# Second self attention with two PSUM banks per batch and chains behind their evictions; mixture gates on one partition per batch

## The diff under test

In the mixture the logits of all four batches are made by one product for each half of the channels and stand on four partitions with 8 experts each, instead of on one partition with 32; the selection runs on these four rows. Ahead of the product that spreads the gates, they are multiplied by a part of the identity, so that partition b holds batch b's gates in its own 8 columns.

In the self attention every batch has two banks of its own, so the waits of TensorE for evictions go. Batches 2 and 3 are taken right ahead of their own chains instead of one chain earlier. The turn, the lift by ScalarE and the product with the output weights are done for each tile of two batches.

```diff
@@ -1839,9 +1839,10 @@
         nc, X, bank = self.nc, self.X, self.bank
         G = B * E0
         wa, wb, wr = self.wa0, self.wb0, self.wr0
-        logits = self.small[0:1, 0:G].rearrange("p (g e) -> p g e", g=B)
-        gates = self.small[0:1, G:2 * G].rearrange("p (g e) -> p g e", g=B)
-        exps = self.small[0:1, 2 * G:4 * G].rearrange("p (r g e) -> p r g e", r=2, g=B)
+        logits = self.small[0:B, 0:E0].unsqueeze(1)
+        gates = self.small[0:B, G:G + E0].unsqueeze(1)
+        exps = self.small[0:B, 2 * G:2 * G + 2 * E0].rearrange("p (r g e) -> p r g e", r=2, g=1)
+        apart = self.small[0:B, 3 * G:4 * G].rearrange("p (g e) -> p g e", g=B)
         gvec = self.small[:, 4 * G:4 * G + B * KR].rearrange("p (b k) -> p b k", b=B)
         with self.room() as sb, self.stage() as (sem, ctx):
             mid = sb("mid", [P, KR, B, QN])
@@ -1874,16 +1875,15 @@
             @block.tensor
             def _(pe):
                 pe.wait_ge(self.mix0_in, 48)
-                for b in range(B):
-                    for k in range(CK):
-                        last = pe.matmul(bank[0][0:1, b * E0:(b + 1) * E0], HT[:, k, TOK + b:TOK + b + 1], wr[:, k, :], start=(k == 0), stop=(k == CK - 1))
+                for k in range(CK):
+                    last = pe.matmul(bank[0][0:B, 0:E0], HT[:, k, TOK:TOK + B], wr[:, k, :], start=(k == 0), stop=(k == CK - 1))
                 last.then_inc(lg_ready, 1)
                 for r in range(KR):
                     for k in range(CK):
                         last = pe.matmul(bank[2 + r][:, 0:TOK], wa[:, k, r * P:(r + 1) * P], HT[:, k, 0:TOK], start=(k == 0), stop=(k == CK - 1))
                     last.then_inc(mid_ready, 1)
                 pe.wait_ge(g_ready, 1)
-                pe.matmul(bank[1][:, 0:G], self.ones[0:1, :], self.small[0:1, G:2 * G], start=True, stop=True).then_inc(g_spread, 1)
+                pe.matmul(bank[1][:, 0:G], self.ones[0:B, :], self.small[0:B, 3 * G:4 * G], start=True, stop=True).then_inc(g_spread, 1)
                 pe.wait_ge(mid_done, KR)
                 for t in range(TT):
                     for r in range(KR):
@@ -1906,9 +1906,9 @@
                     dve.wait_ge(step, steps[0])
 
                 dve.wait_ge(lg_ready, 1)
-                link(dve.tensor_copy(logits, bank[0][0:1, 0:G].rearrange("p (g e) -> p g e", g=B)))
+                link(dve.tensor_copy(logits, bank[0][0:B, 0:E0].unsqueeze(1)))
                 self.top2(dve, link, logits, gates, exps[:, 0], exps[:, 1], to_exp, from_exp, self.scratch)
-                dve.tensor_copy(gvec[0:1, 0, 0:1], gates[0:1, 0, 0:1]).then_inc(g_ready, 1)
+                dve.tensor_tensor(apart, gates.to_broadcast([B, B, E0]), self.ident[0:B, 0:B].unsqueeze(2).to_broadcast([B, B, E0]), ALU.mult).then_inc(g_ready, 1)
                 dve.wait_ge(g_spread, 1)
                 dve.wait_ge(g_ready, 1)
                 spread = bank[1][:, 0:G].rearrange("p (b k two) -> p b k two", b=B, two=2)
@@ -1959,30 +1959,33 @@
             def _(pe):
                 for b in range(B):
                     pe.wait_ge(doubled, b + 1)
-                    for o, n, J in ((0, 2 * C, bank[2 * (b % 2)]), (2 * C, C, bank[2 * (b % 2) + 1])):
-                        if b >= 2:
-                            pe.wait_ge(y_done, 2 * (b - 2) + (1 if o == 0 else 2))
+                    for o, n, J in ((0, 2 * C, bank[2 * b]), (2 * C, C, bank[2 * b + 1])):
                         for k in range(CK):
                             last = pe.matmul(J[:, 0:n], HT2[:, b, k, :, :].rearrange("p t q -> p (t q)"), w1[:, k, o:o + n], start=(k == 0), stop=(k == CK - 1))
                         last.then_inc(y_ready, 1)
-                for b in range(B):
-                    pe.wait_ge(a_ready, b + 1)
-                    last = pe.transpose(bank[4][:, b * P:(b + 1) * P], A[:, b, :], ident[:, :])
-                last.then_inc(turned, 1)
-                pe.wait_ge(lifted, CK)
                 for t in range(TT):
+                    for b in (2 * t, 2 * t + 1):
+                        pe.wait_ge(a_ready, b + 1)
+                        last = pe.transpose(bank[t][:, (b % 2) * P:(b % 2 + 1) * P], A[:, b, :], ident[:, :])
+                    last.then_inc(turned, 1)
+                    pe.wait_ge(lifted, t + 1)
                     for k in range(CK):
-                        last = pe.matmul(bank[6 + t][:, 0:C], AT[:, k, t * P:(t + 1) * P], wo1[:, k, :], start=(k == 0), stop=(k == CK - 1))
+                        last = pe.matmul(bank[2 + t][:, 0:C], AT[:, k, t * P:(t + 1) * P], wo1[:, k, :], start=(k == 0), stop=(k == CK - 1))
                     last.then_inc(o_ready, 1)
 
             @block.scalar
             def _(act):
+                def lift(t):
+                    act.wait_ge(turned, t + 1)
+                    act.activation(AT[:, :, t * P:(t + 1) * P].rearrange("p k (b q) -> p k b q", b=2),
+                                   bank[t][:, 0:2 * P].rearrange("p (b k q) -> p k b q", b=2, k=CK), ACT.Copy).then_inc(lifted, 1)
+
                 for b in range(1, B):
                     act.wait_ge(to_exp, b)
                     act.activation(sc[:, 0:b + 1, :], sc[:, 0:b + 1, :], ACT.Exp, scale=D ** -0.5).then_inc(from_exp, 1)
-                act.wait_ge(turned, 1)
-                for k in range(CK):
-                    act.activation(AT[:, k, :].rearrange("p (b q) -> p b q", b=B), bank[4].rearrange("p (b k q) -> p b k q", b=B, k=CK)[:, :, k, :], ACT.Copy).then_inc(lifted, 1)
+                    if b == 2:
+                        lift(0)
+                lift(1)
 
             @block.vector
             def _(dve):
@@ -1997,13 +2000,13 @@
                     dve.wait_ge(y_ready, 2 * b + 1)
                     for k in range(CK):
                         rows = slice(k * QN, (k + 1) * QN)
-                        y, bias = (x[rows, 0:2 * C].rearrange("p (t k c) -> p t k c", t=2, k=CK)[:, :, k, :] for x in (bank[2 * (b % 2)], self.b1))
+                        y, bias = (x[rows, 0:2 * C].rearrange("p (t k c) -> p t k c", t=2, k=CK)[:, :, k, :] for x in (bank[2 * b], self.b1))
                         last = dve.tensor_tensor(QK[rows, b, :, :], y, bias, ALU.add)
                     last.then_inc(y_done, 1)
                     dve.wait_ge(y_ready, 2 * b + 2)
                     for k in range(CK):
                         rows = slice(k * QN, (k + 1) * QN)
-                        last = dve.tensor_tensor(V[rows, b, :], bank[2 * (b % 2) + 1][rows, k * P:(k + 1) * P], self.b1[rows, 2 * C + k * P:2 * C + (k + 1) * P], ALU.add)
+                        last = dve.tensor_tensor(V[rows, b, :], bank[2 * b + 1][rows, k * P:(k + 1) * P], self.b1[rows, 2 * C + k * P:2 * C + (k + 1) * P], ALU.add)
                     last.then_inc(y_done, 1)
 
                 for b in range(B):
@@ -2013,9 +2016,9 @@
                 dve.tensor_copy(A[:, 0, :], V[:, 0, :]).then_inc(a_ready, 1)
                 take(1)
                 for b in range(1, B):
-                    if b + 1 < B:
-                        take(b + 1)
-                    dve.wait_ge(y_done, 2 * min(b + 2, B))
+                    if b >= 2:
+                        take(b)
+                    dve.wait_ge(y_done, 2 * (b + 1))
                     n = b + 1
                     s3, p3 = sc[:, 0:n, :], prod[:, 0:n, :]
                     heads = p3.rearrange("p s (h d) -> p s h d", d=D)
@@ -2034,7 +2037,7 @@
                 dve.wait_ge(based, TT)
                 for t in range(TT):
                     dve.wait_ge(o_ready, t + 1)
-                    dve.tensor_tensor(X[:, t, :], bank[6 + t][:, 0:C], X[:, t, :], ALU.add).then_inc(o_done, 1)
+                    dve.tensor_tensor(X[:, t, :], bank[2 + t][:, 0:C], X[:, t, :], ALU.add).then_inc(o_done, 1)
 
     def mixture1(self, HT, WE, wg, WG, scratch):
```

## The computation

```python
# x: (4, 512, 256)
def gates(cls_tok, Wr):                      # (4, 256), (8, 256)
    logits = cls_tok @ Wr.T                  # (4, 8)
    top_vals, top_idx = top_k(logits, 2)
    masked = full(-inf).at[rows, top_idx].set(top_vals)
    return softmax(masked, axis=-1)
mid = einsum('blh,erh->belr', x, A)          # 8 experts of rank 64
y = x + einsum('be,belh->blh', gates, einsum('belr,ehr->belh', mid, Bw))

# second self attention: s = 4, b = 512, e = 256, H = 16 heads of D = 16
qkv = (einsum('sbe,fe->sbf', x, in_proj_weight) + in_proj_bias) * gamma
scores = einsum('bsd,btd->bst', q / sqrt(D), k)        # 4 x 4 for each token and head
attn = softmax(where(tril(4, 4), scores, -inf))
out = einsum('bst,btd->bsd', attn, v) * linear_alpha
out = (einsum('sbe,fe->sbf', out, out_proj_weight) + out_proj_bias) * linear_gamma
```

## The kernel as it stood

| what | value |
|---|---|
| time, median of 3 runs | 895.88 us (878.88 to 949.16) |
| the profiled execution's own time | 881.27 us |
| its span | 879.6 us (cores: 873.8 to 879.6 us) |
| granted TensorE clock, mean of a core | 0.924 to 0.930 |
| TensorE busy | 758.9 us (86%) |
| VectorE busy | 526.0 us (60%) |
| ScalarE busy | 441.7 us (50%) |
| first mixture, from its first product to its last addition | 444.0 to 458.5 us |
| second self attention, the same | 463.6 to 494.2 us |

### One profiled run, no edit

The page is one execution under the profiler, slowest core; times in us unless marked ns, Lnnn a source line. Parts: engine busy times, 40 slices in busy tenths (PEclk is TensorE's granted clock), DMA queues, the critical chain, the costliest instruction groups (busy, mean ns, idle before and its releaser), DMA issues. The chain is left out here.

```text
span 879.6 us, 13718 instructions; the slowest of 8 cores (873.8 to 879.6 us)
## 1 busy us (share of the span) xinstructions
PE 758.9 (86%) x4862; PEld 692.4 (79%) x4862; DVE 526.0 (60%) x1316; ACT 441.7 (50%) x885; POOL 223.1 (25%) x153
## 2 busy tenths in 40 slices
PE   1599999955799999999656379999999999999957
PEld 1588888744788989897543279999999999999946
DVE  5645788846365556555356456667566666656554
ACT  2455777626665646444210256664654565454430
POOL 0666888505621405000030221100320131000000
PEclk9799999986899999999778589999999999999978
DMA  8004675416330301040002100002120011200030
GB/s 240 12 17 121 188 221 170 143 47 212 107 103 1 109 26 60 1 145 1 1 0 72 42 25 12 2 1 76 60 76 1 13 48 48 79 19 1 1 96 13
DMA packets 41067, 57.40 MB, mean 65 GB/s; under 512 B 3748, under 2 KB 33832, under 8 KB 41000
## 3 DMA queue, kind: packets, MB, share of 16 engines
q1 hardware_dynamic: 41000, 56.52, 21.0%
HBM read 52.06 MB, written 4.46 MB: 64 GB/s over the span
## 5 line engine op out<-in xcount | busy, mean ns | idle before, releaser
L1484 PE MATMUL banks<-NA,TH 128*128 128x384 f32 (+1 forms) x416 | 123.7, 363 | 0.0
L1574 ACT ACTIVATE TH<-banks 128x512 fp32r<-128x512 f32 (+1 forms) x128 | 66.0, 517 | 76.3 <-PE banks L1470 76.0
L1485 PE MATMUL banks<-NA,TL 128*128 128x192 f32 (+1 forms) x416 | 104.0, 250 | 0.0
L1680 DVE TENSOR_TENSOR TL<-banks,TH 128x512 fp32r<-128x512 f32 (+1 forms) x128 | 74.6, 585 | 39.4 <-ACT TH L1574 38.8
L1485 PEld LDWEIGHTS banks<-NA,TL 128*128 128x128 f32 (+1 forms) x416 | 79.5, 191 | 0.5
L1484 PEld LDWEIGHTS banks<-NA,TH 128*128 128x128 f32 (+1 forms) x416 | 78.2, 188 | 2.0 <-DVE TL L1680 0.2
L1620 ACT ACTIVATE PR<-banks,mneg 128x804 f32<-128x804 f32 x64 | 59.0, 927 | 37.0 <-DVE mneg L1717 37.0
L1076 PE MATMUL banks<-NA,TH 128*128 128x384 f32 (+2 forms) x260 | 76.9, 364 | 0.0
L1470 PE MATMUL banks<-ident,PR 128*128 128x128 f32 (+1 forms) x416 | 66.8, 274 | 0.4 <-DVE UT L1738 0.3
L1077 PE MATMUL banks<-NA,TL 128*128 128x192 f32 (+2 forms) x260 | 65.8, 253 | 0.0
L1684 DVE TENSOR_REDUCE mx<-banks 128x2 f32<-128x804 f32 x64 | 63.1, 985 | 1.6 <-PE banks L1462 1.6
(11 more groups left out here) (352 smaller groups left out, 1963.9 us busy)
## 6 DMA issues: line engine op xcount, KB each, us to landing
first<-in_w_in SPq DMA_DIRECT2D x16, 512.0 KB, 5.9
second<-in_w_out1T SPq DMA_DIRECT2D x16, 512.0 KB, 7.1
raw_in<-in_ctxA SPq DMA_DIRECT2D x6, 804.0 KB, 4.4
raw_in<-in_ctxC SPq DMA_DIRECT2D x6, 804.0 KB, 5.2
we<-wep SPq DMA_DIRECT2D x16, 256.0 KB, 6.7
NA<-we SPq DMA_DIRECT2D x16, 256.0 KB, 4.4
raw_in<-in_ctxN SPq DMA_DIRECT2D x6, 672.0 KB, 4.1
raw_in<-in_ctxN SPq DMA_DIRECT2D x6, 576.0 KB, 3.7
```

What stands on the lines that cost most here:

```text
L1484: pe.matmul(J[:, 0:2 * CC], TH[0:k, t * P:(t + 1) * P], NA[0:k, v % 2, t, :], start=(t == 0), stop=False)
L1485: last = pe.matmul(J[:, 0:CC], TL[0:k, t * P:(t + 1) * P], NA[0:k, v % 2, t, 0:CC], start=False, stop=(t == KT - 1))
L1574: act.activation(TH[0:k, t0 * P:t1 * P], TB[i % 3][0:k, 0:(t1 - t0) * P], ACT.Copy).then_inc(high, 1)
L1680: dve.tensor_tensor(TL[0:k, t0 * P:t1 * P], TB[i % 3][0:k, 0:(t1 - t0) * P], raw(TH[0:k, t0 * P:t1 * P]), ALU.subtract).then_inc(low, 1)
```

## Timing with the edit

New time over old: 0.9962, so close to no change.

| what | before | after |
|---|---|---|
| time, median (lowest to highest of 20 runs each) | 881.75 us (878.88 to 949.16) | 878.14 us (876.38 to 927.34) |
| ratio, with its 95% interval | | 0.9962 [0.9952, 0.9972] |
| span of the profiled execution's cores | 873.8 to 879.6 us, mean 875.9 | 870.2 to 876.7 us, mean 872.4 |
| stage of the first mixture, mean of 8 cores | 14.71 us | 15.26 us |
| normalization behind it | 4.56 us | 4.40 us |

The kernel is 0.38% faster, 3.3 us, with an interval of 2.5 to 4.2 us. The ratio leaves out executions in which one half of the chip was disturbed; they are the long ones in both ranges. A stage is counted from the start of its table load on ScalarE to that of the next stage's, on each core.

A forecast was written before the change was run, and what follows sets the result against it. Both stages bound by VectorE's chains and TensorE's queue order, not its throughput. 1.1 + 2.1 + 0.4 = 3.6 us off 878.88 gives 875; weighting the disturbance, forecast 876 us, range 871 to 894.

The forecast's parts named there:

- More banks bring nothing: Self attention: TensorE's projections never stall on a bank before the change, so the new banks alone bring no gain.
- The first chain waited behind an eviction that it did not need, 1.1 us net: Self attention: chain 1 starts 2.6 us earlier, batch 2's eviction of 1.5 us returns between chains 1 and 2; net 1.1 us.
- The turn, the lift and the output product for each tile of two batches, so that only half of them stays behind the last chain, 2.1 us: End of self attention: halved lift saves 0.3 us, output products leave 1.84 of 3.68 us behind the last chain; 2.1 us together.
- The lift's 0.3 us: End of self attention: the lift of 0.66 us becomes one operation of half that, a gain of 0.3 us.
- the first tile's product and addition: End of self attention: both were to hide under chain 3, the last; no separate size was given.
- The shorter selection of gates is hidden: Mixture: gates ready at 449.4, but the spreading product queues behind mid products that run until 450.5, so no gain shows.
- The fewer logit products bring 0.4 us: Mixture: of the logits' 16 instructions 4 stay, which brings TensorE forward by 0.4 us.
- A colder clock later, the way to slower: Later matmul stages: new TensorE gaps lower the granted clock; half a per cent costs 4 us or more, ending at 881 us.

## Afterwards

### Why the prediction was right, and where a step missed

The main cause of the gain is the self attention: its stage went from 31.36 to 28.43 us on cores of like clock, and with attention's part of the change alone it took 28.38 us. That is 2.9 us beside the 3.3 us by which the kernel became faster. Cores of like clock are those on which TensorE's granted clock fell during the mixture, five of eight before and all eight after; where it does not fall, the stages behind take longer.

- **More banks bring nothing: right.** With two banks for each batch and nothing else, the stage took 31.36 us, as before. TensorE's projections never waited for an eviction; VectorE waited for them.
- **The first chain waited behind an eviction that it did not need, 1.1 us net: right.** With batches 2 and 3 evicted right ahead of their own chains and nothing else, the stage was 1.0 us shorter. The eviction of batch 2 stood ahead of the chain of batch 1 on VectorE and was itself waiting for TensorE, with 1.1 us of idle time. The Trainium skill, "TensorE: Matmul & The Clock Gate", section "Architectural detail: the array is 16× 32×32, not 1× 128×128", says that VectorE and ScalarE take their instructions strictly in order. By that rule, a wait at the head holds all that is behind it, and the trace agrees: the chain's data was there at 473.1 us and the chain began at 475.7.
- **The turn, the lift and the output product for each tile of two batches, so that only half of them stays behind the last chain, 2.1 us: right in kind, 0.2 us too large.** This alone gave 1.9 us. The forecast took half of the 3.68 us that eight product instructions need; four need 2.07 us. In the trace the products start 0.43 us apart, but the second starts 0.59 us after the first and the last takes 0.63 us to its end, and these two spans stay when the products are halved. The lift's 0.3 us came as forecast. That the first tile's product and addition would hide under the last chain was right for the product, which ran even earlier (480.28 to 482.35 us on the slowest core, where that chain starts at 483.39). The addition ran behind the chain, at 488.05 us; it cost nothing there, since VectorE then waited 2.65 us for TensorE.
- **The shorter selection of gates is hidden: right.** The gates were ready 1.4 us earlier in the stage, and the product that spreads them over the partitions issued at 6.35 us instead of 6.41 on the mean of the cores, behind the products of `mid`. With that product moved ahead of half of them, it issued at 4.05 us, as soon as the gates were ready. The stage became about 3 us shorter on two cores, where the output products began 1.4 us or more earlier. On the other six it became 1.2 to 1.5 us shorter, but there the output products began no earlier and ran at twice the granted clock; so that gain is the clock's and not the gates'.
- **The fewer logit products bring 0.4 us: missed.** This is the step that failed. The products of `mid` did start 0.3 us earlier in the stage, but with the mixture's part alone the kernel's ratio was 0.9991 [0.9975, 1.0007], and the stage was 0.15 us shorter on cores of like clock (15.24 against 15.39 us). The forecast took the head start to reach the end of the stage whole. The granted clock is at 0.5 of 2.4 GHz there until 4.5 to 5.5 us into the stage before and 5.0 to 5.4 us after; that moment did not come forward with the earlier start, so an estimate from these rows gives the 0.3 us more at half speed a worth of 0.15 us. The Trainium skill, "TensorE: Matmul & The Clock Gate", section "What's actually happening", says that the window by which the clock is set runs freely and does not start anew with a kernel, so that the moment of the rise varies. The trace agrees: among cores that run the same program the rise came 4.5 to 5.5 us after the stage's start.
- **A colder clock later, the way to slower: real, but it did not come here, and that was luck.** Mean granted clocks of the cores were 0.922 to 0.931 after and 0.924 to 0.930 before, and all that follows the attention took 384.5 us against 384.8 us on the mean of the cores. Single parts of the change did move it. With the order of the evictions alone the long stage of matrix products behind ran at 0.975 instead of 0.980 and took 339.2 to 339.6 us instead of the 337.9 of seven of the eight cores before, and all that follows the attention took 385.4 to 385.5 us on the cores of like clock, about 0.7 us more than before. With the output by tiles alone it took 383.2 to 383.6 us on five cores and 385.5 us on three. The whole change happened to land where the long stage again ran at 0.980, and nothing in the forecast worked that out.
- **The time.** The sum was 3.6 us and the measured gain 3.3 us (2.5 to 4.2). Its terms were 0.1 us too large for the order, 0.2 for the output by tiles and 0.25 for the mixture, so the touched stages explain about 3.0 us on cores of like clock. The forecast of 876 us lay 2 us under the median of 878.14 us, since it started from the lowest of three times, 878.88 us, where the median of more runs before is 881.75 us.

Between the two profiled executions the mean of the cores' spans fell by 3.5 us (875.9 to 872.4). The two touched stages and the normalization between them account for 2.7 us of it (50.79 to 48.08 us); 0.5 us lie ahead of the mixture and 0.3 us behind the attention, in code that was not touched. The stretch in front differs by 6 us and more between cores of one run, so no cause is claimed for it.

It stays open whether the new mixture makes it rarer that the clock stays up through the pause ahead of the output products: it stayed up on 17 of 40 cores with the old mixture and on 1 of 16 with the new one. With the old one it stayed up where it had risen by 5.0 us into the stage and fell where it rose at 5.1 us or later. On 12 of the 16 cores with the new one it rose at 5.1 us or later, where it falls with the old one too, so chance in the moment of the rise can be most of the difference; on three it rose just before 5.0 us and fell all the same. A clock that stays up is worth 0.9 us over the mixture and the two stages behind it (50.22 against 51.14 us in the kernel before), so the mixture's part may have lost on the mean what it gained.

### What to carry to other kernels

- On an engine that works in order, look for an instruction that waits for another engine and stands ahead of work whose data is there; moving it behind that work changed three lines here and made the stage 1.0 us shorter, without a bank more. Extra buffers gave nothing here, as no engine waited for one.
- Read an edit's worth both in its stage and in what follows. With the order of the evictions alone, about 0.7 of the 1.0 us was given back by a lower clock in an untouched stage of 338 us.
- Work that follows the last link of a chain can often be cut so that only the last part of it stays behind the chain. Count what remains by the time of a group of that size (2.07 us for four products), not by a share of the larger group.
- Ahead of shortening a chain, see what its result waits for. Gates that were ready 1.4 us earlier gave nothing that could be seen while their product stood behind 6 us of others in TensorE's order.

### What the runs showed of the hardware

- TensorE's clock fell from 1.0 to 0.5 in the mixture 8.5 to 8.9 us after its start on five of eight cores of before, toward the end of a pause of the engine of 1.9 us (450.8 to 452.7 us, with the fall at 452.5, on the slowest core), and stayed up through the same pause on the other three. It fell on those cores where it had also risen last: at 5.1 us or later, against 5.0 us or earlier. Where it stayed up, the mixture was 1.6 to 2.1 us shorter, but the normalization and the attention behind it were together 0.8 to 1.0 us longer (4.85 against 4.39 us, and 31.65 to 31.93 against 31.31 to 31.39 us). Half of that gain was given back there.
- With the small product that spreads the gates put between the second and the third group of `mid` products, 4.05 us into the stage, the clock rose 8.6 to 8.9 us into the stage on six of eight cores, instead of 5.0 to 5.4, though the rows show TensorE busy for 8.30 of the first 8.75 us. The stage was still shorter. What in that order kept the clock down was not tried; a product that is moved can cost or bring more through the clock than through its own place.
- The same program text behind the attention, a stage of 338 us, took 337.1 to 337.2 us at a granted clock of 0.985, 337.9 to 338.0 at 0.980 and 338.8 to 339.6 at 0.975. Which of them a core had went with what ran ahead of it: with the evictions in the new order alone all eight cores had the last.
- On four partitions with 64 elements each, three of VectorE's steps of the selection took 0.21 us where one partition with 256 elements took 0.41, and those of 8 elements 0.15 where 32 took 0.17. From 256 elements to 64 the time went down to a half and not to a quarter. The first two steps do not follow this: they took 0.31 and 0.65 us after and 0.86 and 0.41 us before.
